# A delta-rule attention layer on eight cores: block inverse in 32x32 blocks, keys scaled in pairs, the score network on TensorE, and one straight program

**Profiler page.** How to read it: one execution, slowest core, us unless ns; L and a number is a source line. 1 busy time by engine, 2 the same in 40 slices (tenths; PEclk the granted TensorE clock), 3 DMA queues, 4 the chain that set the end, 5 groups by cost and what they waited for, 6 DMA issues and landing times. The chain is left out here.

```text
span 2938.3 us, 101438 instructions; the slowest of 8 cores (2911.9 to 2938.3 us)
## 1 busy us (share of the span) xinstructions
PE 2312.3 (79%) x40968; PEld 1603.3 (55%) x40968; DVE 2372.4 (81%) x6754; ACT 1570.6 (53%) x4759; POOL 713.8 (24%) x891
## 2 busy tenths in 40 slices
PE   4857788878888787878778887878778777878788
PEld 2435555655565555655456565555555555555553
DVE  4668988888888889888798978898798888888733
ACT  2356555655556565655555565555555555565411
POOL 1032222222222222222222322222222222222200
PEclk9968877888778889988887788899889888898679
DMA  3000000000000000000000000000000000000100
GB/s 112 11 1 13 2 14 2 14 3 2 14 2 14 2 14 2 15 2 2 15 2 14 2 14 2 14 2 2 15 2 14 2 14 2 14 2 2 61 2 32
DMA packets 16308, 34.96 MB, mean 12 GB/s; under 512 B 2528, under 2 KB 5472, under 8 KB 15456
## 3 DMA queue, kind: packets, MB, share of 16 engines
q1 hardware_dynamic: 15552, 27.10, 3.0%
q10 hardware_dynamic: 288, 1.31, 0.1%
HBM read 26.05 MB, written 2.36 MB: 10 GB/s over the span
## 5 line engine op out<-in xcount | busy, mean ns | idle before, releaser
L710 PE MATMUL h_ps_wide<-yT,wqkv 128*128 128x512 f32 x1152 | 626.6, 677 | 6.5 <-PEq L84 3.5
L787 PE MATMUL h_ps_prods<-h_kqp,h_k 128*32 128x16 f32 (+1 forms) x11776 | 250.2, 198 | 238.3 <-DVE h_k L1397 183.7
L787 PEld LDWEIGHTS h_ps_prods<-h_kqp,h_k 128*32 128x32 f32 x11776 | 200.1, 119 | 296.2 <-DVE h_k L1397 226.7
L1129 ACT COPY h_T<-h_ps_turn 128x256 f32<-128x256 f32 x384 | 142.5, 371 | 404.9 <-PE h_ps_turn L829 404.4
L710 PEld LDWEIGHTS h_ps_wide<-yT,wqkv 128*128 128x128 f32 x1152 | 222.4, 212 | 197.2 <-issue 193.1
L829 PE MATMUL h_ps_turn<-ident,h_N 128*128 128x128 f32 x1536 | 289.1, 319 | 47.9 <-DVE h_N L1455 47.7
L1122 ACT COPY xl<-h_ps_bt 128x256 f32<-128x256 f32 x384 | 143.6, 374 | 311.7 <-PE h_ps_bt L803 306.6
L1393 DVE COPY_PREDICATED lq<-mask,h_ps_prods 128x256 f32<-128x256 uint32 (+1 forms) x448 | 273.9, 611 | 5.8 <-PE h_ps_prods L787 5.8
L829 PEld LDWEIGHTS h_ps_turn<-ident,h_N 128*128 128x128 f32 x1536 | 203.4, 161 | 109.0 <-DVE h_N L1455 75.9
L1432 DVE TENSOR_TENSOR h_kqp<-h_kqp,h_decay_up 128x256 f32<-128x256 f32 (+1 forms) x384 | 217.6, 567 | 53.2 <-PE h_ps_prods L787 53.2
L803 PEld LDWEIGHTS h_ps_bt<-h_T,lq 128*32 128x32 f32 x9728 | 168.6, 124 | 148.3 <-issue 93.7
(11 more groups left out here) (209 smaller groups left out, 5271.2 us busy)
## 6 DMA issues: line engine op xcount, KB each, us to landing
wqkv<-in_wq SPq DMA_DIRECT2D x17, 256.0 KB, 2.8
wqkv<-in_wk SPq DMA_DIRECT2D x17, 256.0 KB, 3.3
wqkv<-in_wv SPq DMA_DIRECT2D x17, 256.0 KB, 4.2
yT<-in_wo SPq DMA_DIRECT2D x1, 4096.0 KB, 13.9
f_x<-in_x SPq DMA_DIRECT2D x3, 1024.0 KB, 11.2
ffn_w<-in_ffn_w SPq DMA_DIRECT2D x1, 1024.0 KB, 7.4
bwT_kept<-bwT SPq DMA_DIRECT2D x1, 1024.0 KB, 3.9
x<-in_x SPq DMA_DIRECT2D x1, 1024.0 KB, 16.5
```

What stands on the lines that cost most here:

```text
L710: mm = pe.matmul(out[:, :], M["wqkv"][:, n % 2, x, t * P:(t + 1) * P], M["yT"][:, t, i * TT:(i + 1) * TT], start=(t == 0), stop=(t == sh.k ...
L787: mm = pe.matmul(out[rows, 0:nq, first:first + n, :], M["k"][:, i % 4, u * P + rows.start:u * P + rows.stop], right[:, :, u * per + first: ...
```

**Starting point.**

- time, median of 3 runs: 2963.0 us (2957.29 to 2970.84)
- span of the profiled execution, its slowest core: 2938.3 us (cores 2911.9 to 2938.3)
- TensorE busy: 2312.3 us, 79%
- TensorE weight loads: 1603.3 us, 55%
- VectorE busy: 2372.4 us, 81%, 6754 instructions
- ScalarE busy: 1570.6 us, 53%, 4759 instructions
- GpSimd busy: 713.8 us, 24%, 891 instructions
- mean granted TensorE clock, core 1: 0.851

**Computes.**

```python
x = x + 0.5 * ffn(layernorm(x))            # binarized weights
x = x + attn(layernorm(x))                 # B=2, T=2048, H=512, 16 heads of 128
x = x + 0.5 * ffn(layernorm(x))
# attn, for each head:
q, k, v = (short_conv(x @ W.T, conv) for q, k, v)        # 4 taps, then silu
v_hat = k @ Wsv.T;  e = v_hat - v
s = stack([sqrt(sum(e*e)+eps), sum(abs(e)), 1 - cos(v_hat, v)])
beta = sigmoid(silu(s @ Wb1.T + bb1) @ Wb2.T + bb2)       # score network, hidden 32
amp  =         silu(s @ Wa1.T + ba1) @ Wa2.T + ba2
g = -exp(A_log) * softplus(k/|k| * amp + dt_bias)         # a decay for each channel
def step(S, (q, k, v, g, b)):
    S = S * exp(g)[:, None]
    S = S + k[:, None] * ((v - k @ S) * b)[None, :]
    return S, (q * scale) @ S
o = rmsnorm(o) * norm_w * sigmoid(gate);  out = o @ Wo.T
```

**Modification.**

- Straight program: one program of 69 slots without loop, bodies or barriers between them; per-head columns are read in the tables instead of being copied.
- Inverse levels 0 to 4 keep only the four 32x32 blocks of the diagonal of each chunk, 128 columns for four chunks instead of 512. VectorE turns them with its own 32x32 transpose, and TensorE no longer turns anything for the inverse. Levels 5 and 6 have code of their own: TensorE multiplies, ScalarE copies the results to their places, GpSimd places the blocks of the diagonal in the full matrix.
- Plain and decayed keys lie next to each other, and one instruction scales both, another rounds both. A decayed query (last tile of a head) has a pair of its own. The products of the decays (`longer_decays`) move from VectorE to GpSimd.
- The score network moves from GpSimd and VectorE to TensorE (one transpose, two products, two products) with ScalarE's silu between.
- The sums of k*k move from GpSimd to ScalarE; signals are split by input and by result, and the raw columns of k and v have a buffer for all four tiles.
- The order of the pieces is changed to fit.

```diff
-            def hidden(j):          # GpSimd, 6 tensor_tensor of 128x256 and one more in weigh_hidden
-...
+            def longer_decays(j, l):                                   # GpSimd
+...
+                two = block_decay(i, l).rearrange("p (n two) -> p n two", two=2)
+                pool.tensor_tensor(block_decay(i, l + 1), two[:, :, 0], two[:, :, 1], ALU.mult).then_inc(Sm["pyramid"], 1)
+            def place_inverse(j):                                      # GpSimd
+...
+                for c in range(4):
+                    strip = slice(32 * c, 32 * c + 32)
+                    a = pool.tensor_copy(full("inverse", j)[strip, :, strip], by_chunk(block_inverse(j), 32)[strip, :, :])
+            def place_turned(j):
+...
+            def place_query_scores(j):
+...
             def level_x(j, l):                                         # TensorE
...
                 for u in range(NU):
-                    out = flat(PS["bt"][:, u * 64:(u + 1) * 64], l)
-                    for left, right, first, n in block_pairs(l):
-                        mm = pe.matmul(out[right, first:first + n, :], scores("inverse", j)[:, 0, u * P + right.start:u * P + right.stop],
-                                       pairs(M["T"][:, :], l)[:, u * per + first:u * per + first + n, 0, :], start=True, stop=True)
+                    for left, right in strips(l):
+                        mm = pe.matmul(flat(PS["bt"][right, 64 * (l - 1) + 16 * u:64 * (l - 1) + 16 * u + 16], l),
+                                       lower("inverse", j)[right, 1, 32 * u:32 * u + 32],
+                                       pairs(M["T"][left, 32 * u:32 * u + 32], l)[:, :, 0, :], start=True, stop=True)
-            def turn_t(j, l):
-...
-                for u in range(NU):
-                    mm = pe.transpose(PS["turn"][:, u * P:(u + 1) * P], M["N"][:, i % 2, u * P:(u + 1) * P], M["ident"][:, :])
+            def level_x5(j):
+...
+            def correct5(j):
+...
+            def level_x6(j):
+...
+            def correct6(j):
+...
+            def hidden(j):                                             # TensorE
+...
+                for g in range(2):
+                    mm = pe.matmul(PS["sums"][:, HIDDEN.start + g * P:HIDDEN.start + (g + 1) * P], M["w1"][:, g * P:(g + 1) * P], M["fT"][:, :],
+                                   start=True, stop=True)
-            def take_t(j, l):                                          # ScalarE
-...
+            def take_level5(j):
+...
+            def take_inverse5(j):
+...
+                for left, right in strips(5):
+                    a = act.copy(full("inverse", j)[left, :, right], by_chunk(PS["bt"][left, P:2 * P], 32))
+            def take_x6(j):
+...
+            def take_inverse6(j):
+...
             def scale_up(j, l):                                        # VectorE
...
-                kq = keys("scores", j).rearrange("p q (n two h) -> p q n two h", two=2, h=hh)[:, :, :, 1, :]
-                before = dl[:, :, 0].unsqueeze(1).unsqueeze(3).broadcast_to([P, nq, n, hh])
-                dve.tensor_tensor(kq, kq, before, ALU.mult).then_inc(Sm["scaled"], 1)
-                k = pairs(M["k"][:, i % 4, :], l)[:, :, 0, :]
-                after = dl[:, :, 1].unsqueeze(2).broadcast_to([P, n, hh])
-                dve.tensor_tensor(k, k, after, ALU.mult).then_inc(Sm["scaled"], 1)
-                nxt = block_decay(i, l + 1) if l < NL - 1 else M["chunk_decay"][:, i, :]
-                dve.tensor_tensor(nxt, dl[:, :, 0], dl[:, :, 1], ALU.mult).then_inc(Sm["scaled"], 1)
-                need(dve, scaled, scaled.at(j, 3 * l + 2))
-                on_grid(kq, "normal")
-                on_grid(k, "normal")
+                both = halves("scores", j, l)
+                by = two.rearrange("p n two -> p two n").unsqueeze(3).broadcast_to([P, 2, n, hh])
+                dve.tensor_tensor(both, both, by, ALU.mult).then_inc(Sm["scaled"], 1)
+                if own("scores", j):
+                    q = pairs(decayed_query(), l)[:, :, 1, :]
+                    dve.tensor_tensor(q, q, two[:, :, 0].unsqueeze(2).broadcast_to([P, n, hh]), ALU.mult).then_inc(Sm["scaled_q"], 1)
+                need(dve, scaled, scaled.at(j, l + 1))
+                on_grid(both, "normal")
+...
             def invert(j, l):
...
-                out = M["N"][:, i % 2, :].rearrange("p (u n two h) -> p u n two h", u=NU, two=2, h=1 << l)[:, :, :, 1, :]
+                out = by_chunk(block_inverse(j), 32).rearrange("p u (n two h) -> p u n two h", two=2, h=1 << l)[:, :, :, 1, :]
                 dve.copy_predicated(out, left_of_pair(l, NU), src).then_inc(Sm["inv"], 1)
+            def turn_inverse(j, l):
+...
+                dve.transpose(M["T"][:, :], block_inverse(j)).then_inc(Sm["turned"], 1)
...
-        head_body(nc, sh, d, 0, "first", M, PS, Sm)
-        with nc.Fori(1, sh.heads // HEADS_A_BODY) as body:
-            head_body(nc, sh, d, body * HEADS_A_BODY, "next", M, PS, Sm)
-        head_body(nc, sh, d, sh.heads, "tail", M, PS, Sm)
+        heads_program(nc, sh, d, M, PS, Sm)
```

More of the change, by code:

```diff
@@ L60, in __init__ @@
     def __init__(self, sem, counts):
-        self.sem, self.counts = sem, counts
+        self.sem, self.counts, self.sums = sem, counts, [0]
     def upto(self, j):
-        return sum(self.counts(i) for i in range(j + 1))
+        while len(self.sums) < j + 2:
+            self.sums.append(self.sums[-1] + self.counts(len(self.sums) - 1))
+        return self.sums[j + 1] if j >= 0 else 0
     def at(self, j, k):
@@ L375, in runs @@
         if stage == "tail":
-            return mode == "tail" and j >= slots - NU
-        if j < 0 or (stage == "finish" and not own(stage, j)):
-            return False
[L380 to L384, removed]
+            return j >= slots - NU
+        if stage == "finish" and not own(stage, j):
+            return False
+        return LAG[stage] <= j < LAG[stage] + work
     def sig(name, stage, per, before=None):
@@ L508, in wide @@
         return PS["wide"][where[j, name][0]]
[L510 to L515, removed]
     def rows_of(head):
-        return slice(head * P, (head + 1) * P) if isinstance(head, int) else bass.ds(head * P, P)
+        return slice(head * P, (head + 1) * P)
     def pairs(ap, l):
@@ L530, in block_decay @@
     def block_decay(i, l):
[L532 to L540, removed]
+        if l == NL:
+            return M["chunk_decay"][:, i, :]
+        return M["decay"][:, i % 2, :] if l == 0 else M["decay_up"][:, i % 2, doff[l] - TT:doff[l] - TT + dlen[l]]
@@ new lines, in keys, with decayed, decayed_query, halves @@
+    def keys(stage, j):
+        i = tile(stage, j)
+        return M["keys"][:, key_row(i) - kinds(stage, j) + 1:key_row(i) + 1, :]
+    def decayed(stage, j):
+        return M["keys"][:, key_row(tile(stage, j)), :]
+    def decayed_query():
+        return M["keys"][:, 0, :]
+    def halves(stage, j, l):
+        h = 1 << l
+        first = key_row(tile(stage, j)) * TT + h
+        both = M["keys"][:, :, :].rearrange("p a t -> p (a t)")[:, first:first + 2 * (TT - h)]
+        return both.rearrange("p (x b h) -> p x b h", x=2, h=h)[:, :, ::2, :]
@@ L554, in sums_of, with raw_columns, conv_weight, head_column @@
+    def raw_columns(i, x, first, n):
+        return M["raw_q"][:, first:first + n] if x == XQ else M["raw"][:, x - XK, i * TT + first:i * TT + first + n]
+    def conv_weight(j, x, t):
+        n = (head_of("project", j) * 3 + x) * TAPS + t
+        return M["conv_tab"][:, n:n + 1]
+    def head_column(table, stage, j):
+        n = head_of(stage, j)
+        return M[table][:, n:n + 1]
     def sums_of(stage, j):
         return tile(stage, j) + (head_of(stage, j) % 2 if own(stage, j) else 0)
[L558 to L563, removed]
+    def strips(l):
+        if l < NB:
+            return [(slice(32 * c, 32 * c + 32), slice(32 * c, 32 * c + 32)) for c in range(4)]
@@ new lines, in lower, with lower5, lower6, block_inverse @@
+    def lower(stage, j):
+        two = tile(stage, j) % 2
+        return M["lower"][:, 2 * two:2 * two + 2, :]
+    def lower5(stage, j):
+        return M["lower5"][:, tile(stage, j) % 2, :]
+    def lower6(stage, j):
+        return M["lower6"][:, tile(stage, j) % 2, :]
+    def block_inverse(j):
+        return M["N"][:, tile("inverse", j) % 2, :]
+    def full(stage, j):
+        return M["full"][:, tile(stage, j) % 2, :].rearrange("p (u n) -> p u n", n=P)
+    def by_chunk(ap, n):
+        return ap.rearrange("p (u n) -> p u n", n=n)
@@ L578, in _, with load_weights @@
         def _(sp):
+            def load_weights(n):
+                if 0 < n < sh.heads:
+                    for x in range(3):
+                        need(sp, proj[x], proj[x].upto((n - 1) * NT - 1))
+                    for x in range(3):
+                        sp.dma_start(M["wqkv"][:, n % 2, x, :], d["wqkv"][x][rows_of(n), :]).then_inc(Sm[f"w_loaded{n % 2}"], 16)
             def load_gate_weights(j):
```

(104 more changed lines are left out.)

792 lines of the change are left out of this document (453 added, 339 removed).

**Predicted.** TensorE and VectorE in step, no single engine, bound the kernel; VectorE falls to some 1760 us, TensorE to 2070, then longest. At 81% busy the span is about 2560, the time 2580 us, range 2400 to 2760.

**Effect.** Slower: a run takes 5.2% more time than it did.

The changed kernel took 3115.2 us (median of four, 3109.88 to 3121.23), the kernel before 2966.9 us beside it: ratio 1.052, 95% interval 1.048 to 1.056. It is slower by about 150 us, where 2580 us and a gain of 13% had been forecast.

The account below looks back on a forecast made before the run.

Parts of the forecast that it names:

- the 240 or so that the prediction had counted: TensorE's busy time: loses the inverse's transposes, gains the score network, so 2312 becomes some 2070 us.
- The score network: Score network moved to TensorE: adds about 50 us to TensorE's work.
- a clock that falls under denser work: TensorE's granted clock: denser work may bring it toward 0.78, within the 0.78 to 0.92 seen before.
- The step that failed first: TensorE in the inverse: losing 1536 transposes saves 289 us of busy time with 48 us of waits.
- TensorE's total: TensorE's busy time: from 2312 to some 2070 us, making it the longest engine, 81% busy instead of 79%.
- Forecast 600 us: VectorE's busy time: falls by about 600 us, from 2372 to some 1760.
- scaling: VectorE, paired keys: one scaling and one rounding each stand for two; over 448 levels some 210 us less together.
- the products of the decays: Seven products for each of 64 units leave VectorE for GpSimd: 130 us, at an estimated average of 0.29 us.
- the picks: VectorE's conditional copies: five narrow levels instead of seven wide ones take some 190 us off the picks.
- the copies of the inverse: VectorE in the inverse: five narrow levels instead of seven wide ones take 165 us off.
- the new 32x32 transposes: VectorE in the inverse: 320 new transposes add an estimated 85 us.
- The way to the other side: Levels 5 and 6: ScalarE copies and GpSimd placements add over 10 us waiting per slot, about 3020 us; slower 0.06.

**Why the prediction was wrong.**

**What made the changed kernel slower.** TensorE is the busiest engine, and it got slower while it had less to do: its mean granted clock fell from 0.85 to 0.88 over the cores to 0.72. Of its two levels, 1.2 and 2.4 GHz, the lower one stood for 24% of the span before and for 55% after (cores 0, 1, 6 and 7 of the profiled run before show a granted clock of 0.81 for another 17%). The projections, 1152 instructions that the change does not touch, went from 626.6 to 706.6 us, because 446 of them began at 1.2 GHz where 137 had: one takes 603 to 612 ns at full speed and 1015 to 1041 at 1.2 GHz. TensorE's whole busy time went from 2312 to 2546 us. If every instruction that began below full speed is priced at what its own group took at full speed, the low clock costs TensorE 303 us before and 575 after, and the work by itself 2010 and 1971 us. That is an estimate from the two traces. By it the clock took 272 us more, and the work fell by 39 us, not by the 240 or so that the prediction had counted. VectorE's 488 us became idle time: 566 us before, 1224 after.

**The score network brought waits.** It was put at 50 us of TensorE, a term for which the prediction shows no row. It took 121 us busy and has 213 us of idle time ahead of it: its second layer stands in TensorE's order behind only some 1.3 us of other work and needs a silu for which ScalarE first takes the keys (1.3 us) and loads a table (1.28 us). Other waits shrank, so that TensorE's idle time as a whole went from 626 to 562 us. With the network on GpSimd and VectorE again the kernel took 3018.0 us, 97 us less. Moving the second layer alone behind three other pieces took its wait from 182 to 47 us and gave 62 us. Left out altogether, 289 us went (2826.2 us), the one variant that beat the kernel before; most of that does not come from its place on TensorE, as the 3018.0 us show.

**The clock rises with work added to TensorE: shown.** With 24 useless transposes of 128x128 added to each slot of the changed kernel the clock rose from 0.72 to 0.78 and 0.81, with 48 to 0.85; the time rose by 105 us and by 112 us, so the second 24 were nearly free. That gives no speed by itself. With 48 the projections still took 758 ns each, so the clock rose elsewhere, around the added work. The Trainium skill, in "TensorE: Matmul & The Clock Gate", section "What's actually happening", says that "the default state is throttled, and activity releases the throttle"; by that rule a kernel with less work for TensorE loses clock, and the runs that add or remove transposes agree. The amount of work does not settle it: with the network taken off TensorE the clock did not fall either, it rose to 0.74, and with all of the load put back it reached only 0.79 to 0.80. By the prediction's reading, a clock that falls under denser work, the added transposes would have lowered it.

**The step that failed first: 289 us of transposes and 48 us of waits taken as saved.** With those transposes reduced to six of 32x32 in the kernel before, and nothing else in the program changed, the group lost 210 us and TensorE's busy time 37; the clock went from 0.86 to 0.82, and the wait stayed at 47 us. The kernel took 2968.0 us against 2947.6, 0.7% more. That time has a second reading: VectorE was as busy as before, and the prediction itself said that taking time from one engine alone gives little. TensorE's total was forecast at 2070 us and was 2546.

**32 rows in place of 128.** Not in the prediction. With 128 rows again in the small products of levels 1 to 4 the changed kernel took 3077.5 us at a clock of 0.76; in ratios to the kernel before that is 1.043 (1.037 to 1.049) against 1.052 (1.048 to 1.056), so the clock rose for sure and the gain in time is barely clear. The instructions are the same in number, and TensorE's busy time fell by 90 us, to 2456 us. In the kernel before, 32 rows left the clock at 0.86 to 0.87.

**VectorE: the terms held, their sum did not.** Forecast 600 us, measured 488. By the sums of the groups scaling fell by 136 us and rounding by 90 (forecast 210 together), the products of the decays by 135 (130), the picks by 174 (190), the copies of the inverse by 160 (165), and the new 32x32 transposes took 100 (85, an estimate without a row; each took 311 ns). That makes 596 us, as forecast, and the network's part on VectorE, which the prediction left out, another 58. But VectorE's instructions overlap at their ends: one of 0.42 us is followed by the next after 0.34 us. The durations of all of them together fell by 680 us, from 2836 to 2157, and busy time, which counts an overlap once, by 488. None of it reached the end.

**The way to the other side** was named as ScalarE's copies and GpSimd's placements at levels 5 and 6, over 10 us a slot, with 3020 us as the time; 10 us in each of 69 slots would have been 690 us, so the 3020 us stood for some 6 us a slot. TensorE's waits for them were small over the whole span: 12.5 us for ScalarE's copy of the scores of level 6, 9.2 us for the turned blocks of level 5, 1.2 us for the copy of level 6. What the prediction put at nothing there is TensorE's own work: the products of the two levels went from 153 to 241 us, 37 of it in 512 new ones. The loss came from the clock and the network instead, and for the clock the prediction had the wrong sign ("denser work may bring the clock toward 0.78").

**What stays open.** With all three loads put back at once (network off TensorE, 128 rows, 24 transposes a slot) the changed kernel took 3087.2 us at a clock of 0.79 to 0.80, where the kernel before, with nearly the same load, has 0.86 and takes 135 us less. Priced as above, most of that gap is clock: 475 us against 303, with some 45 us more work and 63 us less idle time (estimates from the profiled cores). So the order of the pieces or the new chain of the inverse costs clock by itself. In which place of the slot was not tried, and whether the straight program has a share neither. What the kernel would take at the old clock without added work no run shows.

**What to carry to other kernels.**

Work that leaves TensorE is worth its busy time only while the granted clock holds; read the clock, and the mean of an untouched group such as the projections, before and after. Price a removal with a run that removes it alone, and read its busy time as well as its span, since a second engine in step can hold the span. Look at what a new piece waits for before it goes into the order of the busiest engine: 121 us of network brought 213 us of standing ahead of it. When two engines run in step, time taken from one comes back as its waits. Before means are added up to a saving, look whether the instructions overlap.

**What the runs showed of the hardware.**

- The same matmul of 128x128 by 128x512 took 603 to 612 ns where it began at full speed and 1015 to 1041 ns at 1.2 GHz, in both kernels. Its mean over a kernel follows how many begin at which level, not the mean clock of the span: 677 ns at a mean of 0.85, 763 ns at 0.72, but 758 ns at 0.85 with 48 transposes a slot added elsewhere.
- The mean clock moved from 0.72 to 0.85 by adding transposes of a constant that nobody reads. 1536 of them cost 105 us and another 1536 cost 7 us, within the scatter of the runs.
- The clock fell while TensorE's busy share stayed high: in the changed kernel it was 0.68 in a stretch in which TensorE was busy 168 of 200 us, and 0.92 in the kernel before in one with 157 of 200.
- A 32x32-block transpose of 128x128 on VectorE took 311 ns.
- VectorE instructions of 128x256 with a length of 0.42 us started 0.34 us apart.
